# Expert steps: the order of the token rows' turn and split and the gated rows' turn and split is exchanged on three engines

## The edit

In each expert step the token rows of half k+1 are turned on TensorE before the gated rows of half k-1, and ScalarE and VectorE split them in that order too. Nothing else is changed; the amounts of work and all waits stay as they are.

```diff
@@ ScalarE
             def step(i, k, looped, routed, stored):
-                h_split(i, k - 1)
                 if looped or 4 * i + k + 1 < HALVES:
                     x_split(i, k + 1)
+                h_split(i, k - 1)
                 if not stored:
                     for t in hots(4 * i + k - 1):
                         tokens_of(t)
@@ TensorE
             def step(i, k, looped, next_routed, unrolled=False):
-                h_turn(i, k - 1)
                 if looped or 4 * i + k + 1 < HALVES:
                     x_turn(i, k + 1, next_routed)
+                h_turn(i, k - 1)
                 gate_up(i, k)
```

## The program it belongs to

```python
# T = 2048 tokens, H = 512; 16 experts with I = 192, the 4 best per token; one shared expert
x = layernorm(x)
scores = sigmoid(x @ router_w.T)
topk_idx = top_k(scores + e_bias, 4)
combine = scattered, normalised scores of the 4 chosen
for each expert:
    g, u = split(x @ gate_up.T)            # 2 x 192 columns
    routed += combine * ((silu(g) * u) @ down.T)
shared = (silu(x @ shared_gate.T) * (x @ shared_up.T)) @ shared_down.T
```

## The kernel as it stood

| what, in the kernel before | value |
|---|---|
| median time of three runs | 1488.37 us |
| TensorE busy, share of the span | 1259.0 us, 84% |
| VectorE, ScalarE, GpSimd busy | 48%, 39%, 44% |
| DMA, mean over the span | 131 GB/s |
| stretch 500 to 600 us (routed steps): TensorE, VectorE, ScalarE, GpSimd busy | 96.90, 47.03, 68.67, 66.65 us |
| the same stretch: granted clock, DMA share, rate | 1.00, 0.92, 284 GB/s |
| stretch 340 to 380 us (last shared steps, first gathers): TensorE busy, clock | 27.92 us, 0.84 |

### Profiler output for the unedited kernel

The page is one execution under the profiler, slowest core; times in us unless marked ns, Lnnn a source line. Parts: engine busy times, 40 slices in busy tenths (PEclk is TensorE's granted clock), DMA queues, the critical chain, the costliest instruction groups (busy, mean ns, idle before and its releaser), DMA issues.

```text
span 1491.5 us, 22191 instructions
## 1 busy us (share of the span) xinstructions
PE 1259.0 (84%) x7384; PEld 1037.6 (70%) x7384; DVE 712.0 (48%) x1228; ACT 583.8 (39%) x1010; POOL 659.4 (44%) x416
## 2 busy tenths in 40 slices
PE   5546728887899999999962877799999999999998
PEld 2246617776788888878751655688888888888886
DVE  5359896395444444444436998542222222222222
ACT  1446622444566667666651433331211112121111
POOL 0079823324666667667637772123313132331311
PEclk9869875799999999999985988899999999999999
DMA  7088620321698999989957561201001010100002
GB/s 238 27 244 246 178 72 1 113 71 50 220 284 286 288 277 290 278 275 273 264 192 234 168 189 56 85 1 43 8 36 43 0 42 0 42 0 0 0 29 85
DMA packets 90437, 194.96 MB, mean 131 GB/s; under 512 B 13200, under 2 KB 29584, under 8 KB 90384
## 3 DMA queue, kind: packets, MB, share of 16 engines
q1 hardware_dynamic: 77744, 152.83, 32.1%
q0 software_dynamic: 12640, 41.43, 9.8%
HBM read 160.67 MB, written 33.55 MB: 130 GB/s over the span
## 4 chain that ended last, share of the span: by engine, by line
PE 59%; DVE 9%; DMA 4%; issue 3%; POOL 2%; ACT 2%; SPq 1%; DVEq 0%; ACTq 0%; POOLq 0%
PE pB L1528 9%; PE pB L1530 8%; PE pB L1529 8%; PE pA L1528 4%; PE pA L1529 4%; PE pA L1530 4%; PE pA L1669 2%; DVE X L1382 2%; PE pD L1700 2%; DMA dn_raw<-downT 2%; PE pD L1530 2%; PE pC L1530 2%; PE pD L1529 2%; PE pC L1529 2%; PE pD L1528 2%
## 5 line engine op out<-in xcount | busy, mean ns | idle before, releaser
L767 POOL TENSOR_TENSOR fh_lo<-fh,fh_hi 128x512 fp32r<-128x512 f32 x64 | 81.5, 1295 | 400.0 <-ACT fh_hi L1021 400.0
L693 POOL TENSOR_TENSOR gu_lo<-gu_raw,gu_hi 128x1536 fp32r<-128x1536 f32 x49 | 170.8, 3487 | 142.9 <-ACT gu_hi L885 142.9
L1487 DVE TENSOR_TENSOR fh<-fsg,pB 128x512 f32<-128x512 f32 x64 | 44.0, 688 | 321.7 <-ACT fsg L1017 321.7
L1017 ACT ACTIVATE fsg<-pA 128x512 f32<-128x512 f32 x64 | 38.4, 600 | 404.7 <-PE pB L1530 404.7
L1528 PE MATMUL pB<-gu_hi,x_hi 128*128 128x384 f32 x440 | 160.9, 366 | 4.2 <-DVE x_lo L1295 4.2
L1529 PE MATMUL pB<-gu_lo,x_hi 128*128 128x384 f32 x440 | 151.3, 344 | 0.0
L1530 PE MATMUL pB<-gu_hi,x_lo 128*128 128x384 f32 x440 | 151.1, 343 | 0.0
L713 POOL DMA_INDIRECT xr<-Xt,rowtok x94 | 96.7, 1029 | 21.3 <-issue 16.2
L1528 PE MATMUL pA<-f_hi,w_hi 128*128 128x512 f32 x256 | 100.4, 392 | 0.0
L1529 PE MATMUL pA<-f_lo,w_hi 128*128 128x512 f32 x256 | 100.1, 391 | 0.0
L1530 PE MATMUL pA<-f_hi,w_lo 128*128 128x512 f32 x256 | 100.0, 391 | 0.0
(11 more groups left out here) (279 smaller groups left out, 3128.0 us busy)
## 6 DMA issues: line engine op xcount, KB each, us to landing
gu_raw<-gate_upT SPq DMA_DIRECT2D x49, 768.0 KB
Ys<-yo SPq DMA_DIRECT2D x94, 256.0 KB, 4.3
Mb<-M_dram SPq DMA_DIRECT2D x8, 2048.0 KB, 11.1
dn_raw<-downT SPq DMA_DIRECT2D x98, 128.0 KB
dn_raw<-downT SPq DMA_DIRECT2D x49, 192.0 KB
X<-x SPq DMA_DIRECT2D x4, 1024.0 KB, 12.2
ctxTb<-ctxT SPq DMA_DIRECT2D x4, 1024.0 KB, 13.3
cx<-ctx SPq DMA_DIRECT2D x16, 256.0 KB, 5.8
```

What stands on the lines that cost most here:

```text
L693: pool.tensor_tensor(gu_lo[:, p], gu_raw[:, p], gu_hi[:, p].bitcast(F32), ALU.subtract).then_inc(gw_lo, 1)
L767: pool.tensor_tensor(fh_lo[:, k % 2, j], fh[:, j], fh_hi[:, k % 2, j].bitcast(F32), ALU.subtract).then_inc(fh_lo_ready, 1)
L1487: dve.tensor_tensor(fh[:, j], fsg[:, j], pB[:, j], ALU.mult).then_inc(fh_ready, 1)
```

## A guess before measuring

TensorE, 97% busy, was taken to set the routed pace; 5 to 9 us over 47 routed tiles, plus about 2 us from shared tiles, less 1 us for weight loads, made about 8 us: 1480 us, range 1470 to 1488.

## Timing with the edit

New time over old: 0.9932, so faster.

With seven runs of each, the kernel takes 1479.72 us (1476.75 to 1483.91) against 1489.77 us before: a ratio of 0.9932, 95% interval 0.9919 to 0.9945, about 10 us less. The profiled execution took 1483.12 us by its own time, with a span of 1481.4 us, 10.1 us shorter than before.

A forecast was written before the change was run, and what follows sets the result against it.

The forecast's parts named there:

- The gap and what fills it: Routed steps, after the even half's short down product: token-row turns fill TensorE's wait, next product 0.3 to 0.4 us sooner.
- The price of the new split order: Pair's other step, ScalarE late from copying: h_lo ends near 605.2 us, down product some 0.2 us later, half the gain.
- What DMA takes back: Weight loads, already at 92% of the DMA engines, may take back 1 us of the gain.
- The shared steps: 15 steps of the shared tiles, which also wait for gated rows, should give about 2 us.
- The way to slower: Later h_lo holds each pair's down product up by 0.6 us, not 0.2: 14 us, 1502 us; chance of slower 0.10.

## Looking back

### Why the prediction was right, and which of its terms were not

The kernel became about 10 us faster (1489.77 to 1479.72 us), because TensorE no longer waits once per routed tile for the odd half's gated rows: the four turns of the next token rows now run in that gap. With this exchange made on TensorE alone the kernel took 1479.70 us, the whole gain; made on ScalarE and VectorE alone it took 1493.54 us. The forecast was 1480 us.

- **The gap and what fills it.** The forecast said that the turns would run between the short down product of the even half and the gated rows, and bring the next gate and up product 0.3 to 0.4 us sooner. With TensorE's order alone undisturbed pairs of steps (one tile) fell from 8.27 us on average to 7.94: 0.33 us. Right.
- **The price of the new split order.** The forecast let h_lo, the low part of the gated rows, come late in the step where ScalarE has first copied two results out, start the down product some 0.2 us later, and so take half of the gain. The delay is as said: in the changed kernel VectorE makes the low part of the token rows first (606.00 us) and h_lo only at 606.61, the product's first load slips to 607.02 us, and its last matmul starts 0.76 to 0.83 us after the last gate and up matmul instead of 0.64. But the pair pays only 0.07 us (8.01 us with the full change, 7.94 with TensorE's order alone). This is the step that was mis-sized: net 0.26 us a tile and not 0.1 to 0.2, so 47 tiles are worth 12 us and not 5 to 9, as the two kernels with halved gate and up loads show, whose routed stretches differ by 12.1 us. The forecast counted the delay of the product as if all of it reached the next step. In the traces part of it comes back: with TensorE's order alone the gated rows are only just there when their turn comes, and the next gate and up product starts 0.86 to 0.96 us after the down product's last matmul; with the full change it starts 0.81 us after it.
- **What DMA takes back.** The forecast allowed 1 us for weight loads that are already at 92% of the DMA engines. With those loads halved the change is worth 12.3 us, with full loads 10.05: 2.25 us by the median times, within the scatter of the runs. By one trace of each kernel it is nearly 5 (the routed stretch shrinks by 12.1 us with halved loads, by 7.3 with full ones). So the term looks too low, but its size stays open. The loss shows as waits: TensorE for gathered rows 10.8 us in eight places after 400 us, against 2.0 before, and ScalarE for weights 22.9 us against 11.9. One of these places, where the granted clock fell after the wait, cost 3.7 us by itself.
- **The shared steps.** 2 us were allowed, without rows to size them. From the first turn to the first routed turn the three traces with TensorE's new order give 86.0 to 86.7 us, the three with its old order 87.2 to 90.0: of the size allowed, though the same instructions scatter by 1.6 us.
- **The way to slower** was a down product held up by 0.6 us in each pair. Its start moved from 0.18 us behind the start of the last gate and up matmul to 0.27, its last matmul by 0.1 to 0.2 us, and with the late splits alone the loss was 3.8 us.

So a price taken nearly three times too high and, as far as the traces tell, a loss to DMA taken too low left the sum near where it was put. The forecast also counted 8 us down from the 1488.37 us of three runs, where the change measured 10 us from 1489.77. The close agreement is in part luck.

The Trainium skill says in "TensorE: Matmul & The Clock Gate", section "Architectural detail: the array is 16× 32×32, not 1× 128×128", that ScalarE and VectorE take their work strictly in order, while TensorE can pull a weight load ahead of matmuls in flight. The trace agrees: before the change the load of h_hi started with the matmul ahead of it (605.02 beside 605.01 us), and it came 0.27 us after that matmul's start once h_lo, behind the token rows on VectorE, was late.

The Trainium skill also says, in "Perfetto Trace Analysis", section "Identifying the Most-Contended Engine", that the busy share of matmuls is a poor measure of how near TensorE is to its limit, and that the arithmetic done against the peak and the loads' busy share should be used instead. The runs agree on the first point: with halved loads and the new order TensorE's matmul row is 100% busy at pairs of 8.01 us, while the loads are 85% busy, and TensorE's order alone ran pairs of 7.94 us.

### What to carry to other kernels

When an engine that takes its work in order waits once per loop for a chain through other engines, look for an instruction behind the wait that needs nothing from it and is as long as the gap; then follow the same exchange on the helper engines, since there it can cost rather than bring, and need not be made. Size the gain per loop from undisturbed iterations, all of the unrolled ones (here about 8.23 and 8.32 us alternate), and average over as many on both sides. Where DMA is as busy in that loop as here (a share of 0.90 to 0.92), look whether part of the gain is lost to late transfers, and measure it by making the transfers smaller under both orders, with enough runs to resolve a difference of differences.

### What the runs showed of the hardware that was not expected

In the routed loop of the changed kernel the DMA engines moved 284 to 286 GB/s at a share of 0.90 (500 to 700 us) and did not keep the pace evenly: a weight load or a gather was late by up to some 3 us every few tiles. With 384 KB less per tile, at 246 GB/s and a share of 0.81, there was no such wait from 380 to 740 us. Nine tenths of the DMA engines was therefore no comfortable margin here.

A short wait of TensorE can cost more than itself. After 1.94 us without a matmul at 552.3 us, the granted clock stood at 0.50 from 556 to 558 us, and the two steps took 3.7 us longer than undisturbed ones. The trace with the late splits alone has such a place too (matmuls of 0.52 us from 458 to 461 us).
